# Layer 0's attention stream: where the output product of a batch stands

**Trace summary.** How to read it: one execution, slowest core, us unless ns; L and a number is a source line. 1 busy time by engine, 2 the same in 40 slices (tenths; PEclk the granted TensorE clock), 3 DMA queues, 4 the chain that set the end, 5 groups by cost and what they waited for, 6 DMA issues and landing times. The chain is left out here.

```text
span 833.9 us, 19324 instructions
## 1 busy us (share of the span) xinstructions
PE 745.6 (89%) x6352; PEld 468.1 (56%) x6352; DVE 607.5 (73%) x2058; ACT 463.0 (56%) x1485; POOL 425.5 (51%) x424
## 2 busy tenths in 40 slices
PE   6999889888869999899999999998985799999944
PEld 3766666666754444555555455786774655555523
DVE  2766787797786778899999997342347588888856
ACT  2477877674531000888988887100333578776734
POOL 4354655563003657566666666000730378888840
PEclk9999999999989999999999999999995599999976
DMA  9500000000003666400000000440468412222225
GB/s 321 205 2 2 2 2 1 2 2 2 1 0 91 170 169 168 124 2 1 2 2 1 2 2 1 163 165 26 123 249 206 131 56 76 77 75 77 75 71 186
DMA packets 32241, 63.24 MB, mean 76 GB/s; under 512 B 6592, under 2 KB 21068, under 8 KB 31280
## 3 DMA queue, kind: packets, MB, share of 16 engines
q1 hardware_dynamic: 20704, 41.40, 15.5%
q0 software_dynamic: 4896, 11.95, 4.6%
q10 hardware_dynamic: 6544, 8.67, 3.9%
HBM read 41.01 MB, written 9.84 MB: 61 GB/s over the span
## 5 line engine op out<-in xcount | busy, mean ns | idle before, releaser
L1430 ACT ACTIVATE a_room<-a_room,a_nm 128x257 f32<-128x257 f32 x256 | 127.3, 499 | 87.5 <-DVE a_nm L1267 87.5
L1471 POOL TENSOR_TENSOR a_room<-a_room,a_rd 128x1024 f32<-128x1024 f32 x64 | 121.2, 1893 | 52.7 <-DVE a_rd L1275 51.5
L1267 DVE CUSTOM_DVE_ANT_0 a_room<-a_ps,table,NSK 128x256 f32<-128x256 f32 x256 | 107.9, 478 | 0.4 <-PE a_ps L1125 0.4
L838 ACT ACTIVATE l_Pr<-l_Sm,l_nm 128x128 f32<-128x128 f32 (+1 forms) x192 | 88.3, 461 | 32.9 <-DVE l_nm L658 18.9
L924 POOL TENSOR_TENSOR l_Pr<-l_Pr,l_rd 128x256 f32<-128x256 f32 (+1 forms) x80 | 81.9, 1041 | 46.8 <-DVE l_rd L672 46.6
L1125 PEld LDWEIGHTS a_ps<-room 64*128 64x128 f32 x512 | 44.2, 186 | 53.9 <-DVE a_nm L1267 48.8
L1125 PE MATMUL a_ps<-room 64*128 64x256 f32 x512 | 72.3, 402 | 1.4 <-DVE a_nm L1267 1.4
L1247 DVE SCALAR_TENSOR_TENSOR a_room<-a_ps,BQK,table 128x512 f32<-128x512 f32 x80 | 56.4, 747 | 19.0 <-PE a_ps L1206 19.0
L1206 PE MATMUL a_ps<-a_room,W 128*128 128x512 f32 x160 | 69.7, 593 | 0.0
L1153 PE MATMUL a_psO<-a_room,room 128*64 128x512 f32 x256 | 68.8, 617 | 0.0
L1477 POOL TENSOR_TENSOR a_room<-a_room 128x512 f32<-128x512 f32 x20 | 25.4, 1269 | 72.8 <-DVE a_room L1247 72.8
(11 more groups left out here) (333 smaller groups left out, 1782.9 us busy)
## 6 DMA issues: line engine op xcount, KB each, us to landing
room<-a_room SPq DMA_DIRECT2D x96, 64.0 KB, 2.0
room<-a_room ACTq DMA_DIRECT2D x96, 64.0 KB, 2.1
room<-in_w_in SPq DMA_DIRECT2D x1, 6144.0 KB, 18.4
room<-in_c_in SPq DMA_DIRECT2D x1, 4096.0 KB, 14.3
room<-pairs SPq DMA_DIRECT2D x8, 512.0 KB, 7.2
W<-in_w SPq DMA_DIRECT2D x1, 3072.0 KB, 13.2
room<-in_w_out SPq DMA_DIRECT2D x1, 3072.0 KB, 21.0
W<-in_wo SPq DMA_DIRECT2D x1, 2048.0 KB, 9.5
```

Of the source, the lines that this page charges most:

```text
L838: nc.scalar.activation(Pr[:, t % 4, n, 0:n_keys], Sm[:, t % 2, n, 0:n_keys], ACT.Exp, bias=nm[:, t % 2, n:n + 1], scale=-1.0, accum_out=de ...
L1267: nc.vector.tensor_tensor_reduce(out=Sm[:, t % 2, n, 0:S], in0=psS(t)[:, n // 2, n % 2, :], in1=c["window"][:, n % 2, :], scale=-1.0, scal ...
L1430: nc.scalar.activation(Pr[:, t % 4, n, :], Sm[:, t % 2, n, :], ACT.Exp, bias=nm[:, t % 2, n:n + 1], scale=-1.0, accum_out=den[:, t % 2, n: ...
L1471: pool.tensor_tensor(p, p, rd[:, t % 2, :].unsqueeze(2).to_broadcast([P, 4, S]), ALU.mult).then_inc(normed, 1)
```

**Timings so far.**

| what | us |
|---|---|
| median of 3 runs (835.9 to 836.8) | 836.75 |
| the profiled execution, its own time | 835.85 |
| its span in the profile | 833.9 |
| PE busy over the span | 745.6 |
| DVE busy over the span | 607.5 |
| ACT busy over the span | 463.0 |
| POOL busy over the span | 425.5 |
| PE busy between 60 and 166 us (106 us) | 96.78 |
| DVE busy in the same stretch | 77.78 |
| ACT busy in the same stretch | 77.83 |
| POOL busy in the same stretch | 59.10 |

**Task.**

```python
scores = jnp.einsum('bhqd,bhkd->bhqk', Q, K) / dk ** 0.5
scores = jnp.where(causal, scores, -jnp.inf)
probs = jax.nn.softmax(scores, axis=-1)
attn = jnp.einsum('bhqk,bhkd->bhqd', probs, V)
attn = attn.swapaxes(1, 2).reshape(B, S, D)
return jnp.einsum('bsi,io->bso', attn, Wo)
...
x = _layernorm(x + _L0_attn_ref(x, L0_attn_Wq, L0_attn_Wk, L0_attn_Wv, L0_attn_Wo), axis=-1)
x = _layernorm(x + _L0_xattn_ref(x, ctx_2048, ctx_2048, L0_xattn_gamma), axis=-1)
```

**Modification.** In a batch's stream the output product stood ahead of the next batch's first mix. Where the next group is one of self-attention (`late`: batches 0, 1 and 2), it now stands behind mixes: its first half behind the mix of that group's second slot, its second half one slot later. `take`, the root on POOL and `apply` move two steps later with it. The units keep their numbers; the numbers of the events that `mixed` counts follow the new order. The product of batch 3, before the first group of cross-attention, stays where it was.

```diff
@@ -353,14 +353,18 @@
         units, events = 0, 0
         for i, (kind, b, g) in enumerate(self.groups):
             before = self.groups[i - 1] if i > 0 else None
-            if before is not None and before[0] == "self" and before[2] == 3:
-                self.output_at[i] = (before[1], units, events)
+            output = before is not None and before[0] == "self" and before[2] == 3
+            if output:
+                self.output_at[i] = (before[1], units, events + self.late(i))
                 units += 1
-                events += 1
             self.unit.append(units)
-            self.event.append(events)
+            self.event.append(events + (output and not self.late(i)))
             units += self.closes(i)
-            events += 1
+            events += 1 + output
+
+    def late(self, i):
+
+        return self.groups[i][0] == "self"
 
     def closes(self, i):
         kind, b, g = self.groups[i]
@@ -502,17 +506,18 @@
                 if kt == 1:
                     last.then_inc(s["mixed"], 1)
 
-            def output(i):
+            def output(i, t):
                 b, unit, event = plan.output_at[i]
-                if b == 0:
-                    pe.wait_ge(loads["wo0"], 16)
-                pe.wait_ge(s["stored"], unit)
-                for t in range(2):
-                    for j in range(2):
-                        last = nc.tensor.matmul(psO[:, unit % 2, t * D:(t + 1) * D],
-                                                AT[:, 2 * b + j, t * P:(t + 1) * P], WO0[:, j, :],
-                                                start=(j == 0), stop=(j == 1))
-                last.then_inc(s["mixed"], 1)
+                if t == 0:
+                    if b == 0:
+                        pe.wait_ge(loads["wo0"], 16)
+                    pe.wait_ge(s["stored"], unit)
+                for j in range(2):
+                    last = nc.tensor.matmul(psO[:, unit % 2, t * D:(t + 1) * D],
+                                            AT[:, 2 * b + j, t * P:(t + 1) * P], WO0[:, j, :],
+                                            start=(j == 0), stop=(j == 1))
+                if t == 1:
+                    last.then_inc(s["mixed"], 1)
 
             def x_turn(p):
                 pe.wait_ge(s["cross_x"], 2 * p + 2)
@@ -606,9 +611,13 @@
                     turn(t - LT)
                 m = t - LT - 2
                 if 0 <= m < slots:
-                    if m % 2 == 0 and m // 2 in plan.output_at:
-                        output(m // 2)
+                    if m % 2 == 0 and m // 2 in plan.output_at and not plan.late(m // 2):
+                        output(m // 2, 0)
+                        output(m // 2, 1)
                     mix(m)
+                    for half in range(2):
+                        if (m - 1 - half) % 2 == 0 and (m - 1 - half) // 2 in plan.output_at and plan.late((m - 1 - half) // 2):
+                            output((m - 1 - half) // 2, half)
                 if t == slots - 1:
                     x_turn(0)
                     x_turn(1)
@@ -790,10 +799,10 @@
                     kind, b, g = plan.groups[m // 2]
                     if kind == "cross" and g == 1:
                         due[t + 2] = (1, b)
-                m = t - LT - 3
-                if 0 <= m < slots and m % 2 == 0 and m // 2 in plan.output_at:
-                    take(m // 2)
-                    due[t + 2] = (0, plan.output_at[m // 2][0])
+                for m in (t - LT - 3, t - LT - 5):
+                    if m % 2 == 0 and m // 2 in plan.output_at and plan.late(m // 2) == (m == t - LT - 5):
+                        take(m // 2)
+                        due[t + 2] = (0, plan.output_at[m // 2][0])
                 if t == slots + 1:
                     quantise1(0)
                 if t == slots + 2:
@@ -935,7 +944,8 @@
 
             at = {}
             for n, (which, b) in enumerate(roots):
-                step = (2 * [i for i, o in plan.output_at.items() if o[0] == b][0] + LT + 3 if which == 0
+                i = [i for i, o in plan.output_at.items() if o[0] == b][0]
+                step = (2 * i + LT + (5 if plan.late(i) else 3) if which == 0
                         else 2 * plan.groups.index(("cross", b, 1)) + LT + 4)
                 at.setdefault(step, []).append(n)
             for t in range(steps):
```

**Estimate beforehand.** The prediction took TensorE to bound the self-attention stream. From 836.75 us it added 0.75 us for three new waits and took off 0.5 us for a smoother stream: 837.0 us, range 833.8 to 839.8 us.

**After the run.** New time over old: 1.0047, so close to no change.

The changed kernel took 841.23 us (median of 7 runs, 839.15 to 841.46) against 836.8 us before: a ratio of 1.0047, 95% interval 1.0034 to 1.0059. It is slower by about half a per cent.

A forecast was written before the change was run, and what follows sets the result against it.

The forecast's parts named there:

- The wait for the copy into AT is moved, not removed: Self-attention stream: the wait of about 1.07 us goes from the output product to the next batch's first mix.
- The product in two halves is the same work: Output product on TensorE: its 1.97 us of matmuls are moved in two halves, not hidden.
- Without the product PE waits 0.25 us for GpSimd's normalisation: TensorE reaches the next turn at 77.84 us, GpSimd finishes at 78.08 us: some 0.25 us, three times, 0.75 us.
- The waits behind VectorE's burst: TensorE's waits for the maxima and GpSimd behind the output product, 1.7 and 1.4 us, should stay about as they are.
- A smoother stream gives back 0.5 us: Self-attention stream: smoother running may give back some of the waits for the maxima and GpSimd, counted as -0.5 us.
- The terms of the stream add up to the change of the time: Whole kernel: 836.75 us plus 0.75 us of waits less 0.5 us given back makes 837.0 us.
- the forecast's own way to a slower end: VectorE's burst directly ahead of a copy to AT delays later scores: 1 us more per batch, 840.0 us; slower by over 0.2%: 0.27.
- the ways considered: Slower: VectorE's burst delays later scores, 840.0 us. Faster: waits for the maxima and GpSimd both go, 833.65 us.

**Why the prediction was wrong.**

The forecast was 837.0 us, no change to speak of; measured were 841.23 us and, in a second series, 840.1 us. The main cause is a delay that costs twice. The changed stream of layer 0 ends 1.79 us later, and behind it, in the feed-forward stage, TensorE's (PE's) clock falls to its lower level once more than in the old kernel, which costs another 1.64 us. Together that is 3.4 us, inside the 2.8 to 3.9 us of the two series (ratios of 1.0033 and 1.0047). Holding up the old stream by 1.75 us, with nothing else changed, raised the time by as much (ratio 1.0045, 1.0029 to 1.0061) and brought the same fall.

- The wait for the copy into AT is moved, not removed: right. 1.07 us stood before the first output product, and 1.07 us stands before the mix (the value product) that now comes first, three times 3.2 us in all and 1.1 us at the one product that stayed, against 4.2 us at four products.
- The product in two halves is the same work: not quite. For batch 0 one piece added 1.90 us to its step, the halves 1.07 and 1.06 us: 0.23 us more, which the sum didn't hold.
- Without the product PE waits 0.25 us for GpSimd's normalisation ahead of its next transposes (the turn), three times: this didn't happen. The turn started at 78.61 us, while GpSimd's instruction pair of 77.36 us was at work: PE turns the slot two behind, and that pair was the slot one behind. I had paired the wrong slots.
- The waits behind VectorE's burst (the addition of x and the layernorm statistics that follow each output product) stay as they are: this was the step that failed within the stream. For batches 0 and 1 it held: their steps behind the product lost 1.5 us to the burst before and after. With the change in these two alone the stream was 0.61 us longer, about 0.3 us each, most of it the halves. For batch 2 it didn't: two slots later is across the change to cross-attention. With the change in batch 2 alone the stream was 1.21 us longer. VectorE was full for 9 us on end there, and the normalisation of X took 2.29 us instead of 1.14.
- A smoother stream gives back 0.5 us: nothing came back, and no row stood behind that figure. The eight steps from batch 0's product on took 24.50 us instead of 24.35.
- The terms of the stream add up to the change of the time, with nothing put down behind it: this step failed by as much. Between the last scores and layer 1's first, 144.17 us became 145.81 us with no instruction changed.

The range ended at 839.8 us, just short of the 840.0 us of the forecast's own way to a slower end, a VectorE burst that costs an estimated 1 us more a batch. That way had the right engine and about the right size for batch 2 (1.36 us) but not for batches 0 and 1 (0.15 and 0.28 us); the clock was in none of the ways considered.

On the doubled normalisation, the Trainium skill (SBUF — State Buffer, section "Who interferes with whom") says that VectorE's two-port forms and GpSimd take turns on a shared pair of ports, and the later one waits for a whole instruction. The traces agree: beside GpSimd's pieces of 0.6 to 1.0 us the pair of instructions took 1.14 to 1.20 us, beside one of 1.97 us it took 2.28 to 2.29 us, in the kernel before (batch 3) and in the changed one (batches 2 and 3). With GpSimd idle, at 201.56 us in the kernel before, such a pair took 0.73 us.

On the clock, PE had been idle for 2.25 us ahead of a matrix product of the feed-forward stage, the rotation of the fourth pair of token tiles, in every kernel traced but the one with idle matmuls put into that gap. There the granted clock stayed at its upper level (2.4 GHz) in both traces of the old kernel and in that of the change in batch 2 alone; it fell to 1.2 GHz for some 3 us in both traces of the change, in that of the change in batches 0 and 1 alone and in that of the held-up stream. The falls began 0.3 to 1.4 us after the rotation had started, and not in the gap. With idle matmuls in the gap the clock stayed up there and fell some 38 us later instead, at the passage to layer 1, as it did with the change in batch 2 alone. The Trainium skill (TensorE: Matmul & The Clock Gate, section "What's actually happening") says that the lower level is the default and that activity releases it. The trace with the gap filled agrees at that gap: 1.99 us for the rotation, against 2.80 us. But behind the same gap left empty the old kernel's rotation took 1.99 us too, so the gap alone doesn't decide.

What stays open is what sets the place of the fall, and with it how the delay brings it on. It isn't the distance from the start of the execution: the old kernel reached the rotation at 211.70 us in its second trace without a fall, the kernel with the change in batches 0 and 1 alone at 211.51 us with one. From the stream's second scores to the rotation the old kernel took 166.8 us both times, and with the change in batches 0 and 1 alone 167.4 us; but with it in batch 2 alone it was 168.0 us, and the clock fell elsewhere. And that every execution behaves like its profile isn't shown. On average they do: the mean granted clock was 0.957 over three series of the old kernel and 0.9539 to 0.9559 over six of the others, and one more fall of 3.4 us to half the clock would lower it by 0.002. But times of one kernel scatter by several us, and the stage from layer 1 to the end alone took 503.9 to 507.0 us over the eight profiles.

**What to carry to other kernels.**

An operation that is moved by some slots of a software pipeline takes its followers along; look at which slots they land in, and above all whether the pipeline changes its kind of work there. Before counting a wait as gone, read the condition of the next instruction in line: here it waited for the same copy. A delay ahead of a stage where TensorE idles for a couple of us may cost more than itself, because the clock can fall there, as it did here (1.75 us cost 3.4 us in the trace); holding the old kernel up by the same delay shows it in one run.

**What the runs showed of the hardware.**

- A pure delay of 1.75 us cost 1.7 us more behind it, by a clock fall that the undelayed kernel didn't have in either of two traces.
- Filling one idle gap with matmuls kept the clock up there, and the fall came 38 us later at about the same price (1.5 us against 1.5 to 1.6 us).
- Half of an f32 output product (four matmul records) added 1.06 to 1.07 us to a step, the whole (eight) in one piece 1.90 us.
- A pair of `tensor_scalar` instructions on VectorE took 1.14 us or 2.28 us, by the length of the instruction that GpSimd ran beside it (up to 1.0 us, or 1.97 us), and 0.73 us with GpSimd idle.
